# Where a recurrence's products of state and query are summed: one reduction per two steps on VectorE, or a tree of five additions per four steps on GpSimd

## The chip, the cores and the metric

The kernel runs on one core of a Trainium2 chip. The metric is the device time of one execution in microseconds. The core has five engines that run their own instruction streams and meet only through semaphores: TensorE (PE in the rows), VectorE (DVE), ScalarE (ACT), GpSimd (POOL) and SyncE (SP), which issues the DMA transfers.

## The reference, cut to what matters

The program is a stack of six attention and feed-forward layers (its result halved and added), a recurrent layer, and the same stack again. The change is in the recurrent layer. For 2 sequences of 1024 steps and 8 heads it keeps a 32 x 32 state S per sequence and head:

```python
def step(S, inp):
    k, v, q, beta = inp
    kn = k / (norm(k) + 1e-6)
    delta = v - einsum('bhij,bhj->bhi', S, kn)
    S = tanh(beta[..., None] * S + delta[..., None] * kn[..., None, :])
    Sq = einsum('bhij,bhj->bhi', S, q)
    out = Sq * silu(Sq)
    return (S, out)
```

`Sq` of a step isn't needed by any later step: only the output uses it, after the last step. The line of `Sq` is a product of 32 elements with 32 and their sum.

## The kernel before, in words

The 128 partitions hold 4 heads x 32 rows i of the state; the other dimension that is not time is the group g, 4 of them (2 sequences x 2 groups of heads). So a step's state is a tile of 128 partitions x 4 groups x 32 columns, and time has to go step by step. A loop of 128 iterations (`R_ITERS`) does 8 steps (`UNROLL`) each; a half (`BLOCK`) is 4 steps, a pair (`PAIR`) 2.

In a step, for each group:

- VectorE, `delta` (L1116): previous state (`hist`, in SBUF) times the key row (in PSUM, put there by TensorE), times one over beta, accumulated over 33 columns into `nd`. The trace shows a DVE_READ_ACCUMULATOR with each.
- VectorE, `argument` (L1123): key times `nd` plus the previous state, into `arg`.
- ScalarE (L888): tanh of beta times `arg`, into `hist[:, s, g]`, which is a ring of 8 steps.

VectorE's order is written out by hand so that no group waits for its own result: delta of group g+1 stands between delta and argument of group g, and delta of the next step's group 0 stands ahead of argument of this step's group 3. I call one delta and one argument a couple; a step has four.

GpSimd multiplies the new state by the queries, one instruction for all four groups of a step (L493, 128x128, into `qprod`), and copies beta and its inverse for the next half ahead of time (L477, L478, at steps 0 and 4 of an iteration). VectorE sums the products of two steps at a time (`query_sum`, L1129, a TENSOR_REDUCE of 128x256 to 128x8, at the even steps, `LAG` = 4 steps late), into `sq`. TensorE spreads the keys of the next iteration into four PSUM banks (L702, L705), from rows that SyncE loads with five DMAs an iteration (L373, L375).

What each engine waits for: `delta` for `state` (tanh of its group one step before); `argument` for `rdve` (its delta); tanh for `arg_ready`; GpSimd's product for `state`; `query_sum` for `qp_ready`; VectorE at step 1, 3, 5, 7 for `k_spread` and at steps 3 and 7 for `betas_ready`, ahead of the delta of the next step; ScalarE at steps 0 and 4 for `qp_ready` (the products that read the ring's old states must be done); SyncE for `k_spread` and `qp_ready` before it loads the next keys and queries. After the loop ScalarE takes a sigmoid of `sq` (L894), VectorE two products and TensorE the output projection.

GpSimd also works in the feed-forward stack. One of its instructions there is of use below, because it is an addition over 16 short rows (L431: 16 heads, 32 of every 64 columns; the profile calls it 128x512):

```python
for a in (0, h):
    ins = pool.tensor_tensor(dst[:, :, a:a + h], dst[:, :, a:a + h], src[:, :, h - a:DH - a], ALU.add)
```

L439 there is one product over 1024 columns.

## Time and profile before

| | before |
|---|---|
| time, median of 3 runs | 5266.52 us (5263.51 to 5277.69) |
| time of the profiled execution | 5261.41 us |
| its span, first to last instruction | 5259.2 us |
| VectorE busy | 4815.1 us (92%) |
| ScalarE busy | 3658.5 us (70%) |
| GpSimd busy | 2408.1 us (46%) |
| recurrence loop | 1912 to about 3450 us of the span |

The profiled execution lies 5.1 us below the median. The rows give start and length in microseconds, and a group's idle time with what ended it. The lengths of neighbouring rows of an engine can overlap (a `delta` of 0.24 us has the next instruction start 0.16 us behind it), so how fast an engine goes is read from the distance between starts, which is called pitch here.

### The profile page before, as it was taken

The page shows a single profiled execution, that of the slowest core. Times are in us where ns is not written, and L with a number is a line of the kernel's source. Part 1 is how long each engine was busy: PE and PEld are TensorE (multiplying, and loading weights), DVE is VectorE, ACT ScalarE, POOL GpSimd, SP SyncE. Part 2 cuts the span into 40 slices and gives each one's busy share as a digit, 9 for nine tenths or more (in the row PEclk, how much of TensorE's full clock was granted, in tenths as well). Part 3 has the DMA queues.
Part 4 walks back from the last instruction along what each step waited for, and adds up shares of the span by engine and source line. Part 5 has one row for each costly group of instructions (what it writes and reads, how often), then busy time and mean ns, then how long its engine had stood idle before and what let it go on. Part 6 is the DMA issues. An engine that isn't in the chain of part 4 may idle for free.

```text
span 5259.2 us, 199963 instructions
## 1 busy us (share of the span) xinstructions
PE 4265.1 (81%) x63995; PEld 2884.1 (55%) x63995; DVE 4815.1 (92%) x18292; ACT 3658.5 (70%) x8092; POOL 2408.1 (46%) x3045
## 2 busy tenths in 40 slices
PE   6999999999999735555555555559999999999998
PEld 4666666666666413333333333336666666666666
DVE  7999989998999679999999999968999899989998
ACT  4666666666666548888888888846666666666665
POOL 4555545554555113333333333325555555555554
PEclk9999999999999855555555555579999999999999
DMA  4333332433343121111111111113343333333332
GB/s 133 96 105 92 100 101 80 113 96 109 88 108 96 34 56 45 45 45 45 45 45 45 45 44 44 44 54 99 96 113 91 101 96 109 91 106 96 101 96 76
DMA packets 236247, 424.10 MB, mean 81 GB/s; under 512 B 66522, under 2 KB 89904, under 8 KB 234356
## 3 DMA queue, kind: packets, MB, share of 16 engines
q1 hardware_dynamic: 236148, 422.63, 28.8%
q8 instruction: 80, 1.31, 0.1%
q14 instruction: 19, 0.16, 0.0%
HBM read 313.20 MB, written 109.31 MB: 80 GB/s over the span
## 4 chain that ended last, share of the span: by engine, by line
DVE 34%; PE 13%; issue 12%; DVEq 2%; ACT 2%; POOL 1%; POOLq 0%; ACTq 0%
DVE arena L1116 15%; DVE arena L1123 5%; DVE arena L972 4%; PE psM L619 3%; PE psX L602 2%; DVE arena L997 2%; PE rings L541 2%; DVE arena L980 2%; DVE arena L1004 2%; DVE arena L1006 2%; PE psM L654 1%; PE rings L552 1%; PE rings L584 1%; POOL arena L493 1%; PE psM L645 1%
## 5 line engine op out<-in xcount | busy, mean ns | idle before, releaser
L888 ACT ACTIVATE arena<-arena 128x32 f32<-128x32 f32 x4096 | 1318.7, 322 | 263.2 <-DVE arena L1123 242.7
L431 POOL TENSOR_TENSOR arena<-arena 128x512 f32<-128x512 f32 x796 | 995.2, 1279 | 851.5 <-DVE arena L972 843.2
L541 PE MATMUL rings<-wqkv,arena 128*128 (+1 forms) x2400 | 1155.2, 611 | 10.0 <-ACT xres L765 7.5
L972 DVE TENSOR_TENSOR arena<-rings,rope_tab 128x512 f32<-128x512 f32 x1600 | 993.4, 683 | 160.1 <-ACT arena L786 159.8
L439 POOL TENSOR_TENSOR arena<-arena 128x1024 f32<-128x1024 f32 x392 | 742.6, 1905 | 766.3 <-DVE arena L945 766.0
L765 ACT ACTIVATE arena<-rings 128x512 f32<-128x512 f32 x815 | 447.5, 599 | 602.2 <-PE rings L552 384.4
L493 POOL TENSOR_TENSOR arena<-arena 128x128 f32<-128x128 f32 x1024 | 442.2, 432 | 645.2 <-ACT arena L888 635.9
L786 ACT ACTIVATE arena<-rings 128x512 f32<-128x512 f32 x800 | 478.3, 598 | 353.7 <-PE rings L541 342.9
L702 PE MATMUL rings<-arena 4*128 (+1 forms) x516 | 313.3, 709 | 394.5 <-DMA arena<-kq_dram 378.0
L541 PEld LDWEIGHTS rings<-wqkv,arena 128*128 128x128 f32 x2400 | 415.5, 192 | 375.2 <-issue 350.1
L702 PE MATMUL psM<-arena 4*128 (+1 forms) x516 | 312.6, 707 | 301.4 <-DVE arena L1123 301.4
L1116 DVE SCALAR_TENSOR_TENSOR arena<-arena,rings 128x33 f32<-128x33 f32 x2049 | 493.7, 241 | 17.2 <-DVEq L1136 1.0
L1123 DVE SCALAR_TENSOR_TENSOR arena<-rings,arena 128x32 f32<-128x32 f32 x2048 | 507.4, 248 | 0.0
L1123 DVE SCALAR_TENSOR_TENSOR arena<-psM,arena 128x32 f32<-128x32 f32 x2048 | 505.5, 247 | 0.0
L1116 DVE SCALAR_TENSOR_TENSOR arena<-arena,psM 128x33 f32<-128x33 f32 x2048 | 490.0, 239 | 0.0
L980 DVE TENSOR_REDUCE arena<-arena 128x16 f32<-128x1024 f32 x400 | 475.1, 1206 | 7.6 <-ACT arena L786 7.6
L602 PEld LDWEIGHTS psX<-arena 64*64 64x64 f32 x25088 | 391.5, 135 | 117.8 <-issue 117.8
L602 PE MATMUL psX<-arena 64*64 64x32 f32 x25088 | 408.4, 220 | 41.2 <-issue 13.9
L552 PE MATMUL rings<-ident,arena 128*128 128x128 f32 x3136 | 413.5, 275 | 19.8 <-POOL arena L439 17.3
L552 PEld LDWEIGHTS rings<-ident,arena 128*128 128x128 f32 x3136 | 360.2, 141 | 63.0 <-POOL arena L439 18.9
L619 PE MATMUL psM<-arena,wo 128*128 128x256 f32 x1536 | 358.2, 387 | 19.7 <-issue 11.0
L702 PEld LDWEIGHTS rings<-arena 4*128 4x128 f32 x516 | 128.2, 307 | 410.0 <-issue 372.3
(130 smaller groups left out, 7496.4 us busy)
## 6 DMA issues: line engine op xcount, KB each, us to landing
arena<-v_dram SPq DMA_DIRECT2D x784, 256.0 KB, 4.4
v_dram<-v_al SPq DMA_DIRECT2D x198, 512.0 KB, 2.8
arena<-kq_dram SPq DMA_DIRECT2D x516, 128.0 KB, 2.5
wqkv<-in_ffn_Wqkv SPq DMA_DIRECT2D x13, 1536.0 KB
wo<-in_ffn_Wo SPq DMA_DIRECT2D x52, 128.0 KB
w<-in_ffn_W SPq DMA_DIRECT2D x13, 341.0 KB
kq_dram<-arena SPq DMA_DIRECT2D x64, 64.0 KB, 2.0
arena<-kq_dram SPq DMA_DIRECT2D x129, 16.0 KB
```

The costliest lines, as they stand in the source:

```text
L431: ins = pool.tensor_tensor(dst[:, :, a:a + h], dst[:, :, a:a + h], src[:, :, h - a:DH - a], ALU.add)
L439: pool.tensor_tensor(z, z, rn[:, at:at + HEADS].unsqueeze(2).broadcast_to([P, HEADS, DH]), ALU.mult).then_inc(done[f"nrm_{'qk'[t]}", b], 1)
L541: pe.matmul(bank if name != "v" else bank.rearrange("p (k d) -> p k d", d=DH), xs[:, b, :], w, start=True, stop=True).then_inc(done[name, ...
L552: ins = pe.transpose(bank[:, j * P:(j + 1) * P], turned[:, b, at:at + P], ident[:, :])
L602: ins = pe.matmul(psX[odd * DH:(odd + 1) * DH, at:at + WIN], v_win[e * DH:(e + 1) * DH, b, w, k * DH:(k + 1) * DH], pT[e * DH:(e + 1) * DH ...
L619: ins = pe.matmul(y_ps, wo[:, half, c, :], oT[:, c, :, :], start=(c == 0), stop=(c == PAIRS - 1))
L702: pe.matmul(key_banks[k][:, :, 0:RN], spread[:, :], kq_in[:, bass.ds(it % 2, 1), k * PAIR * STEP:(k + 1) * PAIR * STEP], start=True, stop= ...
L888: act.activation(hist[:, s, g, 0:RN], arg[:, g, :], ACT.Tanh, scale=betas[:, s // BLOCK, 0, s % BLOCK, g:g + 1]).then_inc(state, 1)
L972: ins = dv.tensor_tensor(dst[:, b, at:at + BANK].rearrange("p (h d) -> p h d", d=DH), src, tab, ALU.mult)
L980: dv.tensor_reduce(ss[:, at:at + HEADS], squares[:, b, t * INNER:(t + 1) * INNER].rearrange("p (h d) -> p h d", d=DH), AX_X, ALU.add).then ...
L1116: dv.scalar_tensor_tensor(out=spent[:, g, :], in0=hist[:, (s - 1) % UNROLL, g, :], scalar=betas[:, s // BLOCK, 1, s % BLOCK, g:g + 1], in1 ...
L1123: dv.scalar_tensor_tensor(out=arg[:, g, :], in0=key(s, g, RN), scalar=nd[:, g:g + 1], in1=hist[:, (s - 1) % UNROLL, g, 0:RN], op0=ALU.mult ...
```

## The change: what it does

VectorE no longer sums. After the fourth product of a half, GpSimd waits for its own products (`qp_ready`), then adds in place: columns 0 to 15 and 16 to 31 of each of 16 rows (4 steps x 4 groups), then 8 and 8, 4 and 4, 2 and 2, each but the first behind a wait for the one before (`halved`), and at last column 0 and column 1 into `sq`, which loses its four leading rows. `sq_ready` now counts halves, and is waited for by GpSimd itself ahead of the first product of a half. The four memsets of `qprod` ahead of the loop become one increment of the semaphore. The products, the copies, the state update and the DMAs are the same.

```diff
--- before.py
+++ after.py
@@ -193,8 +193,7 @@
         nt_r = prep([P, 3, SLOTS // 2 * RH])
         kq_in = loop([4, 2, UNROLL * GR * RN])
         queries = loop([P, 2, UNROLL, GR, RN])
-        SQ_0 = LAG
-        sq = loop([P, SQ_0 + T, GR])
+        sq = loop([P, T, GR])
         hist = loop([P, UNROLL, GR, RN + 1])
         spent = loop([P, GR, RN + 1])
         nd = loop([P, GR])
@@ -235,6 +234,7 @@
         k_spread = sem("k_spread")
         beta_inverted = sem("beta_inverted")
         qp_ready = sem("qp_ready")
+        halved = sem("halved")
         sq_ready = sem("sq_ready")
         state = sem("state")
         arg_ready = sem("arg_ready")
@@ -289,6 +289,7 @@
         PAIRS_N = UNROLL // PAIR
         STEP = GR * RN
         S_0 = 2 + GR
+        HALVINGS = 4
 
         N_PIECES = [3, SLOTS // 4, SLOTS // 4, RG * SLOTS // 4, RG * SLOTS // 4, SLOTS]
         PIECE = [sum(N_PIECES[:n]) for n in range(len(N_PIECES) + 1)]
@@ -468,14 +469,26 @@
                 pool.memset(hist[:, :, :, 0:RN], 0.0).then_inc(state, 1)
                 pool.memset(hist[:, :, :, RN:RN + 1], 1.0).then_inc(state, 1)
 
-                for s in range(LAG):
-                    pool.memset(qprod[:, UNROLL - LAG + s, :, :], 0.0).then_inc(qp_ready, 1)
+                pool.sem_inc(qp_ready, LAG)
+                pool.sem_inc(sq_ready, START)
 
                 def betas_of(it, hb):
 
                     at = bass.ds(it * UNROLL + hb * BLOCK, BLOCK)
                     pool.tensor_copy(betas[:, hb, 0, :, :], beta[:, at, :]).then_inc(betas_ready, 1)
                     pool.tensor_copy(betas[:, hb, 1, :, :], beta_inv[:, at, :]).then_inc(betas_ready, 1)
+
+                def sums(it, hb):
+
+                    z = qprod[:, hb * BLOCK:(hb + 1) * BLOCK, :, :]
+                    pool.wait_ge(qp_ready, it * UNROLL + (hb * BLOCK + BLOCK + START + LAG))
+                    n = RN // 2
+                    while n > 1:
+                        pool.tensor_tensor(z[:, :, :, 0:n], z[:, :, :, 0:n], z[:, :, :, n:2 * n], ALU.add).then_inc(halved, 1)
+                        n //= 2
+                        pool.wait_ge(halved, it * (HALVES * HALVINGS) + (hb * HALVINGS + HALVINGS - (n.bit_length() - 1)))
+                    pool.tensor_tensor(sq[:, bass.ds(it * UNROLL + (hb * BLOCK), BLOCK), :], z[:, :, :, 0], z[:, :, :, 1],
+                                       ALU.add).then_inc(sq_ready, 1)
 
                 pool.wait_ge(beta_inverted, 2)
                 betas_of(0, 0)
@@ -488,11 +501,13 @@
                             betas_of(it, 1)
                         if s == BLOCK:
                             betas_of((it + 1) % R_ITERS, 0)
-                        if s % PAIR == 0:
-                            pool.wait_ge(sq_ready, it * PAIRS_N + (s // PAIR + 1 - (UNROLL - LAG) // PAIR + 1))
+                        if s % BLOCK == 0:
+                            pool.wait_ge(sq_ready, it * HALVES + (s // BLOCK + START))
                         pool.tensor_tensor(qprod[:, s, :, :], hist[:, s, :, 0:RN],
                                            queries[:, bass.ds(it % 2, 1), s, :, :].squeeze(1),
                                            ALU.mult).then_inc(qp_ready, 1)
+                        if s % BLOCK == BLOCK - 1:
+                            sums(it, s // BLOCK)
 
             for ph in range(phases):
                 if ph:
@@ -722,7 +737,7 @@
                     bank = (psX, psR)[slot // (SLOTS // 2)]
                     at = slot % (SLOTS // 2) * DIM
                     for g in range(RG):
-                        ins = pe.matmul(bank[:, at:at + DIM], sq[:, SQ_0 + ps * P:SQ_0 + (ps + 1) * P, b * RG + g],
+                        ins = pe.matmul(bank[:, at:at + DIM], sq[:, ps * P:(ps + 1) * P, b * RG + g],
                                         w_t[:, 9 + g, :], start=(g == 0), stop=(g == RG - 1))
                 ins.then_inc(cell_y, 1)
 
@@ -887,11 +902,11 @@
                             act.wait_ge(arg_ready, it * (GR * UNROLL) + (GR * s + g + 1 + START))
                             act.activation(hist[:, s, g, 0:RN], arg[:, g, :], ACT.Tanh,
                                            scale=betas[:, s // BLOCK, 0, s % BLOCK, g:g + 1]).then_inc(state, 1)
-                act.wait_ge(sq_ready, (T + LAG) // PAIR)
+                act.wait_ge(sq_ready, R_ITERS * HALVES + START)
                 act.wait_ge(in_kq, 16 * (R_ITERS + 1))
                 act.wait_ge(in_q, 64 * (R_ITERS + 1))
                 act.wait_ge(k_spread, PAIRS_N * (R_ITERS + 1))
-                act.activation(gate, sq[:, SQ_0:, :], ACT.Sigmoid).then_inc(gate_r, 1)
+                act.activation(gate, sq[:, :, :], ACT.Sigmoid).then_inc(gate_r, 1)
 
             begin(act, ACT_ORDER)
             act.wait_ge(consts, CONSTS)
@@ -1124,12 +1139,6 @@
                                             in1=hist[:, (s - 1) % UNROLL, g, 0:RN],
                                             op0=ALU.mult, op1=ALU.add).then_inc(arg_ready, 1)
 
-                def query_sum(rows, s):
-
-                    dv.tensor_reduce(sq[:, rows, :].rearrange("p t g -> p (t g)"),
-                                     qprod[:, s:s + PAIR, :, :].rearrange("p t g j -> p (t g) j"),
-                                     AX_X, ALU.add).then_inc(sq_ready, 1)
-
                 dv.wait_ge(state, 2)
                 dv.wait_ge(k_spread, 1)
                 dv.wait_ge(betas_ready, 2)
@@ -1145,23 +1154,17 @@
                         argument(s, 1, at + 2)
                         delta(s, 3, st + 4)
                         argument(s, 2, at + 3)
-                        if s % PAIR == 0:
-                            dv.wait_ge(qp_ready, it * UNROLL + (s + PAIR + START))
-                            query_sum(bass.ds(it * UNROLL + s, PAIR), (s - LAG) % UNROLL)
                         if s % PAIR == PAIR - 1:
                             dv.wait_ge(k_spread, it * PAIRS_N + (s // PAIR + 2))
                         if s % BLOCK == BLOCK - 1:
                             dv.wait_ge(betas_ready, it * (2 * HALVES) + (2 * (s // BLOCK) + 4))
                         delta((s + 1) % UNROLL, 0, st + per + 1)
                         argument(s, 3, at + 4)
-                for s in range(0, LAG, PAIR):
-                    dv.wait_ge(qp_ready, T + s + PAIR + START)
-                    query_sum(slice(T + s, T + s + PAIR), (s - LAG) % UNROLL)
-                dv.wait_ge(sq_ready, (T + LAG) // PAIR)
+                dv.wait_ge(sq_ready, R_ITERS * HALVES + START)
                 base += per * T + 1
                 per = 0
                 chain[0], chain[1] = base, 0
-                g1, s1 = gate.rearrange("p t g -> p (t g)"), sq[:, SQ_0:, :].rearrange("p t g -> p (t g)")
+                g1, s1 = gate.rearrange("p t g -> p (t g)"), sq[:, :, :].rearrange("p t g -> p (t g)")
                 dv.wait_ge(gate_r, 1)
                 link(dv.tensor_tensor(g1, g1, s1, ALU.mult))
                 dv.tensor_tensor(s1, g1, s1, ALU.mult).then_inc(cell, 1)
```

On VectorE, the start of the loop's body (step 0; L1116 and L1131 are `delta`, L1123 and L1138 `argument`, L1129 `query_sum`). Before:

```order
L1116 SCALAR_TENSOR_TENSOR arena<-arena,rings 128x33 [waits state]
L1122 REGISTER_ALU
L1123 SCALAR_TENSOR_TENSOR arena<-rings,arena 128x32 [waits rdve]
L1149 ISA
L1129 ISA [waits qp_ready]
L1129 TENSOR_REDUCE arena<-arena 128x8
L1115 REGISTER_ALU
L1116 SCALAR_TENSOR_TENSOR arena<-arena,rings 128x33 [waits state]
```

The same place now:

```order
L1131 SCALAR_TENSOR_TENSOR arena<-arena,rings 128x33 [waits state]
L1137 REGISTER_ALU
L1138 SCALAR_TENSOR_TENSOR arena<-rings,arena 128x32 [waits rdve]
L1130 REGISTER_ALU
L1131 SCALAR_TENSOR_TENSOR arena<-arena,rings 128x33 [waits state]
```

The reduction, its wait for GpSimd and its two register instructions are gone; the order of all other VectorE instructions of the loop is unchanged.

On GpSimd, the end of the first half and the start of the second (L493 and L506 are the product, L477 and L478 the first copy of betas, L478 and L479 the second). Before:

```order
L493 ISA [waits state]
L493 TENSOR_TENSOR arena<-arena 128x128
L485 REGISTER_ALU
L477 ISA [waits state]
L477 REGISTER_ALU
L477 COPY arena<-arena 128x16
L478 ISA
L478 COPY arena<-arena 128x16
L492 REGISTER_ALU
L493 ISA [waits sq_ready]
L493 TENSOR_TENSOR arena<-arena 128x128
```

The same place now, from the last product of the half to the wait ahead of the first copy:

```order
L506 TENSOR_TENSOR arena<-arena 128x128
L484 REGISTER_ALU
L487 TENSOR_TENSOR arena<-arena 128x16x16 [waits qp_ready]
L489 REGISTER_ALU
L487 TENSOR_TENSOR arena<-arena 128x16x8 [waits halved]
L489 REGISTER_ALU
L487 TENSOR_TENSOR arena<-arena 128x16x4 [waits halved]
L489 REGISTER_ALU
L487 TENSOR_TENSOR arena<-arena 128x16x2 [waits halved]
L490 ISA [waits halved]
L490 TENSOR_TENSOR arena<-arena 128x16
L498 REGISTER_ALU
```

Behind these rows come L478 to L506 as L477 to L493 before. So the five additions stand between the last product of a half and the copies of betas for the next one, which VectorE waits for.

## Rows read from the trace of the kernel before

**Rows 1.** The page: busy time, and VectorE's line of 40 slices.

```profile
PE 4265.1 (81%) x63995; PEld 2884.1 (55%) x63995; DVE 4815.1 (92%) x18292; ACT 3658.5 (70%) x8092; POOL 2408.1 (46%) x3045
...
DVE  7999989998999679999999999968999899989998
```

**Rows 2.** Busy time by stretch: one loop iteration, then the whole loop.

```profile
2500.89:2512.91 12.02, 6.88 (x16) 3.99 (x16) 11.89 (x101) 10.30 (x33) 4.11 (x12) 0.50 0.15 45
1912.00:3452.00 1540.00, 881.31 (x2048) 510.81 (x2048) 1522.88 (x12802) 1318.75 (x4096) 527.42 (x1538) 0.50 0.15 45
```

**Rows 3.** Groups of instructions, 2000 to 3000 us (busy us, mean ns | idle).

```profile
L888 ACT ACTIVATE arena<-arena 128x32 f32<-128x32 f32 x2663 | 857.4, 322 | 142.9 <-DVE arena L1123 129.6
L1116 DVE SCALAR_TENSOR_TENSOR arena<-arena,rings 128x33 f32<-128x33 f32 x1332 | 320.9, 241 | 10.5
L493 POOL TENSOR_TENSOR arena<-arena 128x128 f32<-128x128 f32 x666 | 287.6, 432 | 420.0 <-ACT arena L888 414.0
L1129 DVE TENSOR_REDUCE arena<-arena 128x256 f32 x333 | 136.2, 409 | 0.0
```

**Rows 4.** Timeline, two steps between sums: start us, length us, engine, line.

```profile
2501.88 0.41 DVE L1129 TENSOR_REDUCE arena<-arena 128x256 f32 x1
2502.21 0.24 DVE L1116 SCALAR_TENSOR_TENSOR arena<-arena,rings 128x33 f32<-128x33 f32 x1
2502.66 2.62 ACT L888 ACTIVATE arena<-arena 128x32 f32<-128x32 f32 x8 [0.33 <-DVE arena L1123]
...
2502.70 0.25 DVE L1123 SCALAR_TENSOR_TENSOR arena<-rings,arena 128x32 f32<-128x32 f32 x1
...
2503.52 0.24 DVE L1116 SCALAR_TENSOR_TENSOR arena<-arena,rings 128x33 f32<-128x33 f32 x1
...
2504.83 0.41 DVE L1129 TENSOR_REDUCE arena<-arena 128x256 f32 x1
```

**Rows 5.** Timeline at the end of one iteration and the start of the next.

```profile
2499.81 1.31 ACT L888 ACTIVATE arena<-arena 128x32 f32<-128x32 f32 x4
...
2500.35 0.24 DVE L1116 SCALAR_TENSOR_TENSOR arena<-arena,rings 128x33 f32<-128x33 f32 x1
...
2500.51 0.25 DVE L1123 SCALAR_TENSOR_TENSOR arena<-psM,arena 128x32 f32<-128x32 f32 x1
2500.89 0.25 DVE L1116 SCALAR_TENSOR_TENSOR arena<-arena,rings 128x33 f32<-128x33 f32 x1
...
2501.29 0.43 POOL L493 TENSOR_TENSOR arena<-arena 128x128 f32<-128x128 f32 x1 [0.80 <-ACT arena L888]
```

**Rows 6.** Timeline: GpSimd's copies and product, and the DMAs' way to TensorE.

```profile
2503.26 0.20 POOL L477 COPY arena<-arena 128x16 f32 x1 [1.54 <-ACT arena L888]
2503.29 0.27 SPq L373 DMA_DIRECT2D arena<-kq_dram  x1
...
2503.66 0.43 POOL L493 TENSOR_TENSOR arena<-arena 128x128 f32<-128x128 f32 x1
...
2505.41 1.21 PE L702 MATMUL rings<-arena 4*128 x2 [2.76 <-DMA arena<-kq_dram]
```

**Rows 7.** The page's GpSimd group, then single lines: ns least/median/most.

```profile
L431 POOL TENSOR_TENSOR arena<-arena 128x512 f32<-128x512 f32 x796 | 995.2, 1279 | 851.5 <-DVE arena L972 843.2
...
L493 POOL TENSOR_TENSOR arena<-arena x1024: 427/432/438, 1914.7 to 3450.8; 128x128 f32<-128x128 f32 x171
...
L1116 DVE SCALAR_TENSOR_TENSOR arena<-arena,rings x2049: 230/241/249, 1911.6 to 3449.9; 128x33 f32<-128x33 f32 x187
```

**Rows 8.** Timeline: a GpSimd instruction released by VectorE.

```profile
998.35 0.23 DVE L945 SCALAR_TENSOR_TENSOR arena<-nt 128x64 f32<-128x64 f32 x1
...
998.65 1.90 POOL L439 TENSOR_TENSOR arena<-arena 128x1024 f32<-128x1024 f32 x1 [7.71 <-DVE arena L945]
```

**Rows 9.** Timeline behind the loop's last step.

```profile
3450.81 0.43 POOL L493 TENSOR_TENSOR arena<-arena 128x128 f32<-128x128 f32 x1 [0.80 <-ACT arena L888]
...
3452.28 3.62 ACT L894 ACTIVATE arena<-arena 128x4096 f32<-128x4096 f32 x1 [1.65 <-PE psM L705]
```

## The prediction, on record before the changed kernel ran

> **What bounds the kernel now.** First the page: VectorE is the busiest engine and is at nine tenths or more through all slices of the recurrence, where the other engines are not [rows 1]. Then the busy time of that stretch: in 1540 us of loop VectorE is busy 1523, ScalarE 1319, GpSimd 527; one iteration of 8 steps takes 12.02 us [rows 2]. Then the groups: ScalarE's tanh has 142.9 us of idle time in 1000, ended by VectorE's `argument`; GpSimd's product waits for ScalarE; in front of the sums there is no idle time at all, so they never wait for GpSimd's products [rows 3]. So the loop goes at VectorE's pace, and the timeline gives that pace. From the delta behind one sum to the next sum eight couples take 2504.83 - 2502.21 = 2.62 us, 0.3275 each; a sum holds the queue for 2502.21 - 2501.88 = 0.33 us, less than its 0.41 of length because the tail overlaps [rows 4]. At the loop's end argument and next delta are 0.38 apart where half a couple is 0.16: the branch costs 0.22 [rows 5]. The iteration is then 32 x 0.3275 + 4 x 0.33 + 0.22 = 10.48 + 1.32 + 0.22 = 12.02 us, the number of [rows 2]. Nothing is left over for a wait.
>
> **What goes.** Four sums an iteration, 128 iterations: 512 x 0.33 = 169 us, if nothing else takes their place. Three things could, in the order of what is late next.
>
> ScalarE. Its eight tanh in a row take 2.62 us, just VectorE's pace, and then it is idle for 0.33, just the sum [rows 4]. Had it been slower than VectorE by itself, part of that idle time would have gone on catching up. So it can do 0.3275 a tanh, and its mean length of 322 ns [rows 3] is the least that I would ask of it. What the trace can't show is a loop without these pauses; ScalarE's own branch now hides behind VectorE's 0.22, and it still will. Bounds for an iteration: 32 x 0.322 + 0.22 = 10.52 if VectorE turns out to have followed ScalarE, and 10.70 + 0.22 = 10.92 if both branches come in a row. I take 10.70, the number that VectorE's rows give.
>
> The way round: delta, argument, tanh, next delta of the same group. Argument at 2502.70 ends at 2502.95, its tanh is the second of the run from 2502.66 and ends at 2503.31, and the delta that needs it starts at 2503.52 [rows 4]. No sum stands between, so this is the way round as it will be, with 0.21 us from tanh to delta. I can't tell how much of the 0.21 is signal time, but the pace holds with it.
>
> GpSimd. Added for every half, 256 times: five additions with a wait ahead of each; the products and copies stay. Same operation, same engine: 128 columns take 432 ns, 512 take 1279 [rows 7], so 2.21 ns a column on 150 ns. 256, 128, 64, 32 and 16 columns come to 715 + 432 + 291 + 220 + 185 = 1843 ns. A wait costs 0.07 us from VectorE's end to GpSimd's start (998.58 to 998.65) [rows 8] and 0.17 from ScalarE's (tanh ends at 2501.12, product at 2501.29), with a register instruction between [rows 5]. The trace shows no wait of GpSimd for itself; I take 0.10 and the tree is 2.35 us. Bounds: the four small ones at the pitch of a copy, 0.13 [rows 6], the first at 0.43, waits of 0.07 make 1.3; the first at 1.279, the others at 0.432, waits of 0.17 make 3.9. The value goes by the line through two rows of the same operation, which lie on both sides of 256 columns.
>
> The half's load is 4 x 0.43 for products, 0.40 from first copy to product [rows 6], and 2.35: 4.5 us, where the half will be 5.24 (the one with the branch 5.46). It fits. The order matters too, since the additions now delay the copies of betas. Count from the end of the half's last tanh: product from 0.17 to 0.60, tree to 2.95, both copies (0.13 + 0.20, and up to 0.28 for the waits ahead) to at most 3.6. VectorE asks for them at the next half's end, ahead of a delta that stands 0.77 before the last tanh's end (2500.35 against 2501.12) [rows 5]: 5.24 - 0.77 = 4.47. That leaves 0.9 us. After that three products can be made up before the fourth is due. ScalarE's wait for the products that read the old states is four steps behind and not near. The wait of the first product for `sq_ready` lies behind the copies.
>
> The rest. Keys: DMA issued at 2503.29, TensorE starts at 2505.41, 4.5 us into the iteration [rows 6, 5]; the keys are asked for at its end, at 10.7. TensorE is busy 6.88 us of the iteration [rows 2] and keeps up; its granted clock, 0.50 (1.2 GHz) here, I leave as it is. The memsets ahead of the loop are at most 4 x 0.43 and stand before a wait for VectorE: nothing. Behind the loop the last product ends at 3451.24 and the sigmoid starts at 3452.28, held by TensorE [rows 9]; with the tree it starts at about 3451.24 + 2.35 + 0.1 = 3453.7, 1.4 later. The two last sums were under TensorE's cover.
>
> **Sum.** 5261.4 - 169 + 1.4 = 5094 us for the profiled execution. Medians lie 5.1 above that execution, so 5099 for the median.
>
> **A rule against it.** The product L493 shows 427 to 438 ns over all 1024, though VectorE is never idle beside it, and VectorE's delta 230 to 249 ns, though GpSimd is at work in a third of the time [rows 7, 2]: neither holds the other up. The Trainium skill, "Perfetto Trace Analysis", Optimizing Scalar/DVE Operations, says of moving work between GpSimd and VectorE that, for a shared SBUF port, it "might not help"; "SBUF — State Buffer", Who interferes with whom, narrows that to VectorE instructions with two SBUF inputs. Both tensor operands of the loop's VectorE instructions are one in SBUF and one in PSUM, and by the second page nothing happens. The trace agrees so far, at a third of the load.
>
> **Rivals.**
>
> GpSimd sets the pace. If the short additions cost nearly the 128-column price or the waits go to 0.17 and over, the tree is 3.3 to 3.9 us and the half 1.72 + 0.40 + tree = 5.4 to 6.0. In the middle, 5.7 for 6.01 now: 256 x 0.31 = 79 us gained, 5188. For it: nothing in the trace is shorter than 0.43 with two inputs. Against: copies of 16 columns take 0.20. 11 in 100.
>
> ScalarE or the way round takes part of the gain: without pauses small delays add up, the iteration is 10.9 to 11.4, the time 5125 to 5190. 8 in 100.
>
> The tree is priced by the row, not the column: slower. L431 has 16 rows in 1279 ns, and each addition has 16 rows. If that length were its rows', the tree is 5 x 1.28 + 0.85 = 7.2 us, the half 9.4, and 256 x 3.4 = 860 us are added: 6125. It decides from a tree of 3.9 us on. Against: 128 columns in 4 rows take 432 [rows 7]; and GpSimd's 1024 columns take 1.90 [rows 8], from which 1.64 ns a column follow, so that L431's 12 further rows are left at most (1279 - 432 - 384 x 1.64) / 12 = 18 ns each. 4 in 100. The Trainium skill, "GPSIMD Engine Reference", Performance pitfalls for Q7 kernels, has a price per read command of 102 cycles; if each row were one, 85 ns a row by its clock, which by my estimate from that page would put 1.4 us on each addition. L431 with 16 rows in 1279 ns leaves no room for that.
>
> VectorE and GpSimd do get in each other's way once GpSimd works 85% of the time: slower, or no gain. A couple may grow by 1.32 / 32 = 0.041 us before all is lost; by 0.05 the iteration is 12.3 and the time 5304. Against it the least and most of [rows 7]. 4 in 100.
>
> **Chances.** Forecast 72, GpSimd's pace 11, ScalarE or the way round 8, rows 4, port 4, something else 1. A measurement can tell 0.3%, some 16 us, from no change. Faster: 72 + 11 + 8 = 0.91; slower 0.07; the same 0.02. The forecast's own range is 5080 (near the 10.52 bound: 128 x 0.18 = 23 less) to 5125 (10.92: 28 more). The range goes on to 5180 and takes in most of the second rival and half of the first.
>
> **What would show it.** In the profile after: iteration 10.70 us and loop 1370; couple still 0.3275; tanh's idle time down from 142.9 us to some 20 in 1000 (the branch, 0.22 in 10.7); no idle time on VectorE but the branch; additions of about 0.71, 0.43, 0.29, 0.22, 0.19; GpSimd idle before the fourth product of a half by some 0.5 us. Idle time of VectorE at steps 4 and 0, released by GpSimd's copies, would mean the first rival; deltas beyond 249 ns the port; tanh back to back without any idle time ScalarE.

## The result, and the profile after

The changed kernel takes 5102.0 us (median of 4 runs, 5090.2 to 5112.1), the kernel before, run beside it on the same chip, 5266.4 us (4 runs). The ratio is 0.9683, with a 95% interval of 0.9656 to 0.971. The forecast was 5099. The profiled execution took 5096.8 us where the sum had 5094. Single runs of one kernel scatter by more than these 3 us, so that closeness is partly luck; the loop's length below is the better test. Run again beside the later experiments, the same kernel gave 5109.5 (5 runs, 5096.5 to 5114.8) and a ratio of 0.9696 (0.9683 to 0.9709).

First the page of the kernel after, against [rows 1]:

```profile
PE 4271.5 (84%) x63995; PEld 2886.0 (57%) x63995; DVE 4647.6 (91%) x17778; ACT 3656.7 (72%) x8092; POOL 2895.9 (57%) x4321
...
DVE  7999989998999849999999999869999899989998
```

VectorE has 514 instructions and 168 us less, GpSimd 1276 instructions and 488 us more. VectorE is still the fullest engine of the loop. The line numbers have moved: `delta` is L1131 now, `argument` L1138, the tanh L903, the product L506, the four halvings L487, the last addition of the tree L490, the two copies L478 and L479, the sigmoid L909.

One iteration of 8 steps and then the loop, by engine, against [rows 2] (elapsed us, then busy us of PE, PEld, VectorE, ScalarE and GpSimd; the granted clock is the third number from the end):

```profile
2508.66:2519.37 10.71, 6.88 (x16) 3.99 (x16) 10.59 (x97) 10.31 (x33) 7.94 (x22) 0.50 0.18 51
1919.10:3290.50 1371.40, 879.51 (x2044) 509.60 (x2044) 1355.33 (x12290) 1318.63 (x4096) 1013.68 (x2810) 0.50 0.18 50
```

An iteration went from 12.02 to 10.71 us (10.70 forecast) and its VectorE rows from 101 to 97: four reductions gone. From the first `delta` to the last (least and most start of that line) the loop took 1538.3 us before, 1911.6 to 3449.9 in [rows 7], and takes 1370.9 now, 1919.1 to 3290.0 below. These 167.4 us are 512 sums of 0.327.

The pace and the one break in it, from the timeline of VectorE and ScalarE at a turn of the loop:

```profile
2508.29 0.24 DVE L1138 SCALAR_TENSOR_TENSOR arena<-psM,arena 128x32 f32<-128x32 f32 x1
2508.66 0.25 DVE L1131 SCALAR_TENSOR_TENSOR arena<-arena,rings 128x33 f32<-128x33 f32 x1
...
2509.11 10.49 ACT L903 ACTIVATE arena<-arena 128x32 f32<-128x32 f32 x32 [0.23 <-DVE arena L1138]
...
2519.37 0.25 DVE L1131 SCALAR_TENSOR_TENSOR arena<-arena,rings 128x33 f32<-128x33 f32 x1
```

From `argument` at 2508.29 to the next `delta` at 2508.66 lie 0.37 us, where inside the body 0.16 lie: the branch, as in [rows 5]. ScalarE's 32 tanh of an iteration now stand as one run of 10.49 us, 0.328 apart, and its only larger pause is the 0.23 that it inherits from VectorE's branch. The pauses of 0.33 ahead of every eighth tanh in [rows 4] are gone.

GpSimd from the end of one tree to the end of the next half, from its timeline, against [rows 6]:

```profile
2501.07 0.21 POOL L490 TENSOR_TENSOR arena<-arena 128x16 f32 x1 [0.18 <-POOL arena L487]
2501.72 0.20 POOL L478 COPY arena<-arena 128x16 f32 x1 [0.44 <-ACT arena L903]
...
2502.13 1.20 POOL L506 TENSOR_TENSOR arena<-arena 128x128 f32<-128x128 f32 x3
2503.81 0.43 POOL L506 TENSOR_TENSOR arena<-arena 128x128 f32<-128x128 f32 x1 [0.48 <-ACT arena L903]
2504.32 2.03 POOL L487 TENSOR_TENSOR arena<-arena 128x256 f32<-128x256 f32 x4
2506.55 0.21 POOL L490 TENSOR_TENSOR arena<-arena 128x16 f32 x1 [0.20 <-POOL arena L487]
2506.86 0.20 POOL L478 COPY arena<-arena 128x16 f32 x1
2506.99 0.20 POOL L479 COPY arena<-arena 128x16 f32 x1
2507.21 1.21 POOL L506 TENSOR_TENSOR arena<-arena 128x128 f32<-128x128 f32 x3
2509.06 0.43 POOL L506 TENSOR_TENSOR arena<-arena 128x128 f32<-128x128 f32 x1 [0.64 <-ACT arena L903]
```

After the tree and the copies three products are made up in one go. Then GpSimd waits 0.64 us for the fourth (0.48 in the other half): the spare time that was forecast as some 0.5. The copies end at 2507.19. The `delta` that reads them starts at 2508.12, undelayed, so 0.93 us lie between; 0.9 were forecast. In the half whose tree is followed by GpSimd's own loop turn the copies end at 2502.06 and their `delta` starts at 2502.88: 0.82.

The additions by form over the loop, and the groups of tanh and product in the same 1000 us as [rows 3] (busy us, mean ns | idle before, what ended it):

```profile
L487 POOL TENSOR_TENSOR arena<-arena 128x256 f32<-128x256 f32 x255 | 185.0, 725 | 19.9
L487 POOL TENSOR_TENSOR arena<-arena 128x128 f32<-128x128 f32 x255 | 123.8, 486 | 20.0
L487 POOL TENSOR_TENSOR arena<-arena 128x64 f32<-128x64 f32 x255 | 81.2, 318 | 20.0
L487 POOL TENSOR_TENSOR arena<-arena 128x32 f32<-128x32 f32 x255 | 67.5, 265 | 20.0
L490 POOL TENSOR_TENSOR arena<-arena 128x16 f32 x255 | 54.7, 214 | 48.9 <-POOL arena L487 48.9
...
L903 ACT ACTIVATE arena<-arena 128x32 f32<-128x32 f32 x2989 | 962.5, 322 | 37.9 <-DVE arena L1138 20.9
L506 POOL TENSOR_TENSOR arena<-arena 128x128 f32<-128x128 f32 x746 | 304.5, 429 | 114.5 <-ACT arena L903 105.3
```

Last, the range of `delta` and of the product over the loop (ns least/median/most), and what stands behind the last step, against [rows 7] and [rows 9]:

```profile
L1131 DVE SCALAR_TENSOR_TENSOR arena<-arena,rings x2049: 226/239/249, 1919.1 to 3290.0; 128x33 f32<-128x33 f32 x187
L506 POOL TENSOR_TENSOR arena<-arena x1024: 422/428/441, 1921.9 to 3291.0; 128x128 f32<-128x128 f32 x171
...
3290.98 0.43 POOL L506 TENSOR_TENSOR arena<-arena 128x128 f32<-128x128 f32 x1 [0.65 <-ACT arena L903]
...
3293.94 3.62 ACT L909 ACTIVATE arena<-arena 128x4096 f32<-128x4096 f32 x1 [3.13 <-POOL arena L490]
```

From last product to sigmoid 2.96 us now, 1.47 before: 1.5 more, and GpSimd's tree is what releases it.

The loop and the tail give -167.4 + 1.5 us; the profiled executions differ by 164.6. The loop of after begins 7.5 us later (1919.1 against 1911.6), in layers that the change doesn't touch, and the layers behind it are some 6 us shorter. In the kernels of this study, all with the same code there, the loop begins anywhere from 1911.6 to 1923.9. So the loop's own length, read from `delta`'s first and last start, is the sharper measure of what an edit in it does, and it stands beside each time below.

### The profile page after: what moved, and what is told of

Read it like the earlier page. It is cut to its first block, busy times and chain, and to the rows that moved or that the text cites. A ratio compares the mean times of both kernels' runs of the same rounds, so it can differ in the third digit from the quotient of the medians.

```text
span 5094.8 us, 200855 instructions
## 1 busy us (share of the span) xinstructions
PE 4271.5 (84%) x63995; PEld 2886.0 (57%) x63995; DVE 4647.6 (91%) x17778; ACT 3656.7 (72%) x8092; POOL 2895.9 (57%) x4321
## 4 chain that ended last, share of the span: by engine, by line
DVE 37%; PE 13%; issue 10%; DVEq 2%; ACT 1%; POOL 0%; ACTq 0%; POOLq 0%
DVE arena L1131 17%; DVE arena L1138 6%; DVE arena L987 4%; PE psM L634 3%; PE psX L617 2%; DVE arena L1012 2%; DVE arena L995 2%; DVE arena L1019 2%; PE rings L556 2%; DVE arena L1021 2%; PE psM L669 1%; PE rings L567 1%; PE rings L599 1%; PE psM L660 1%; DVEq L1130 1%
## 5 line engine op out<-in xcount | busy, mean ns | idle before, releaser
L903 ACT ACTIVATE arena<-arena 128x32 f32<-128x32 f32 x4096 | 1318.9, 322 | 95.7 <-DVE arena L1138 72.2
L506 POOL TENSOR_TENSOR arena<-arena 128x128 f32<-128x128 f32 x1024 | 418.1, 429 | 158.6 <-ACT arena L903 146.0
L487 POOL TENSOR_TENSOR arena<-arena 128x256 f32<-128x256 f32 (+3 forms) x1024 | 459.3, 449 | 80.2
L1131 DVE SCALAR_TENSOR_TENSOR arena<-arena,rings 128x33 f32<-128x33 f32 x2049 | 488.1, 238 | 17.0 <-DVEq L1145 1.0
L1138 DVE SCALAR_TENSOR_TENSOR arena<-rings,arena 128x32 f32<-128x32 f32 x2048 | 502.0, 245 | 0.0
L1138 DVE SCALAR_TENSOR_TENSOR arena<-psM,arena 128x32 f32<-128x32 f32 x2048 | 498.3, 243 | 0.0
L1131 DVE SCALAR_TENSOR_TENSOR arena<-arena,psM 128x33 f32<-128x33 f32 x2048 | 483.1, 236 | 0.0
```

The costliest lines, as they stand in the source:

```text
L903: act.activation(hist[:, s, g, 0:RN], arg[:, g, :], ACT.Tanh, scale=betas[:, s // BLOCK, 0, s % BLOCK, g:g + 1]).then_inc(state, 1)
L1131: dv.scalar_tensor_tensor(out=spent[:, g, :], in0=hist[:, (s - 1) % UNROLL, g, :], scalar=betas[:, s // BLOCK, 1, s % BLOCK, g:g + 1], in1 ...
L1138: dv.scalar_tensor_tensor(out=arg[:, g, :], in0=key(s, g, RN), scalar=nd[:, g:g + 1], in1=hist[:, (s - 1) % UNROLL, g, 0:RN], op0=ALU.mult ...
```

## Experiments

**The tree left out.** Edit, to the kernel after: the four halvings go, the last addition stays. So the outputs `sq` lack 30 of the 32 terms of each sum.

```
-                    n = RN // 2
-                    while n > 1:
-                        pool.tensor_tensor(z[:, :, :, 0:n], ..., ALU.add).then_inc(halved, 1)
-                        n //= 2
-                        pool.wait_ge(halved, ...)
```

> The changed kernel without its four halving additions: GpSimd adds only columns 0 and 1 of each row, so the sums are left out in substance. Theory (VectorE's own queue sets the loop, the tree lies wholly beside it): an iteration stays at 10.70 us, only the tail behind the loop is some 2 us shorter, 5100 us within noise of the changed kernel's 5102. Rival (the tree's reads cost VectorE or ScalarE something that the gain hides): a couple drops below 0.3275 us and the time below 5090.

Measured: 5102.1 us, ratio 0.9687 (0.9668 to 0.9706); loop 1371.3 us, with the tree 1370.9. `delta` has a median of 240 ns without the tree's halvings and 239 with them. GpSimd's work costs nothing here: neither its queue nor a shared path to memory sets the end.

**Tree and sum both.** Edit, to the kernel after: on VectorE, where the old sum stood, a reduction of the same size over constant data into a scratch tile, with no wait.

```
+                        if s % PAIR == 0:
+                            dv.tensor_reduce(junk, beta[:, 0:PAIR * RN, :]..., AX_X, ALU.add)
```

> The changed kernel, with the tree on GpSimd, and again a reduction of 128x256 on VectorE at every even step (over other data, its result unused, no wait for GpSimd). Theory: 512 x 0.33 = 169 us come back and nothing else, an iteration of 12.02 us, about 5268 us, the time of the kernel before. Rival (the gain came from the waits and semaphores that went with the sum, not from the queue time): less than half comes back, under 5190. Rival (GpSimd and VectorE hold each other up): more than the kernel before, over 5280.

Measured: 5273.3 us, ratio 1.0008 (0.9997 to 1.0019); loop 1538.0 us, before 1538.3. The groups of this kernel, 2000 to 3000 us:

```profile
L904 ACT ACTIVATE arena<-arena 128x32 f32<-128x32 f32 x2664 | 857.8, 322 | 142.5 <-DVE arena L1139 129.4
...
L1159 DVE TENSOR_REDUCE arena<-arena 128x8 f32<-128x256 f32 x333 | 135.6, 407 | 0.0
```

Both are the rows of before to within 1 us [rows 3]. With the reduction back in the queue the whole gain is gone, though nothing waits for it. So the gain is VectorE's queue time and nothing else that these runs can resolve.

**How much more GpSimd bears.** Edit, to the kernel after: behind each tree one (then two, then five) further additions of 128 columns on cells that are read no more, each with the tree's kind of wait behind it.

```
+                    for n in range(1):
+                        pool.tensor_tensor(z[:, :, :, RN // 2:RN // 2 + 8], ..., ALU.add).then_inc(extra, 1)
+                        pool.wait_ge(extra, it * (HALVES * 1) + (hb * 1 + n + 1))
```

> The changed kernel with one more addition of 128 columns and its own wait behind each tree, on columns no longer used: 0.43 + 0.08 = 0.51 us more on GpSimd for each half, 1.02 an iteration. GpSimd's idle time ahead of the fourth product of a half is now 0.48 and 0.64 us in turn, 1.12 an iteration. Theory: it fits, 5102 us, the idle times fall to about 0 and 0.13. Rival (the order binds before the load does: copies of betas come too late for VectorE): VectorE gets idle time at steps 3 or 7 and the time rises by 10 us or more. Rival port: deltas and arguments of VectorE get longer.

> The same with two more additions behind each tree: 2.04 us an iteration against 1.12 of idle time. Theory: GpSimd now sets the pace, 10.70 + 0.92 = 11.62 us an iteration, 118 us more, 5220 us; VectorE waits. If GpSimd had more room than its idle time shows: 5102 to 5150. If its lateness cost more than its load (copies late for VectorE, which then starts late): over 5260.

> The changed kernel with five more additions of 128 columns behind each tree, each with its wait. With two more the iteration was 12.05 us, and the second of them cost 0.56 us. Theory (GpSimd's load alone sets the pace from there on): 12.05 + 2 x 3 x 0.56 = 15.4 us an iteration, 5278 + 430 = 5708 us. Rival (late copies let VectorE's and GpSimd's waits add up): over 5750.

Measured: one, 5129.4 us, ratio 0.9736 (0.9719 to 0.9752), loop 1398.7; a miss, it was expected to be free. Two, 5278.0, ratio 1.0021 (1.0009 to 1.0032), loop 1541.7; a miss too, 5220 were expected. Five, 5727.6 (2 runs), ratio 1.0876, loop 1989.9; close to the 5708 expected. Timeline of the kernel with one:

```profile
2506.92 0.21 POOL L491 TENSOR_TENSOR arena<-arena 128x16 f32 x1 [0.20 <-POOL arena L488]
2507.09 0.48 POOL L494 TENSOR_TENSOR arena<-arena 128x128 f32<-128x128 f32 x1
2507.94 0.20 POOL L479 COPY arena<-arena 128x16 f32 x1 [0.37 <-ACT arena L907]
2508.07 0.20 POOL L480 COPY arena<-arena 128x16 f32 x1
2508.29 1.60 POOL L510 TENSOR_TENSOR arena<-arena 128x128 f32<-128x128 f32 x4
2508.39 0.25 DVE L1135 SCALAR_TENSOR_TENSOR arena<-arena,rings 128x33 f32<-128x33 f32 x1
```

The profile's `<-ACT` ahead of the copy is the inference for a wait that was long fulfilled; what ended here is the wait for the extra addition. From the last tree addition to the copy it is 1.02 us, where after has 0.31: 0.71 for an addition of 0.48. The four products now come in one run, so GpSimd is never idle but for its own waits. And the copies end at 2508.27, 0.12 ahead of the `delta` that needs them: that `delta` is one that comes late. Against after, an iteration has three longer distances on VectorE: 0.07 and 0.05 at the two deltas behind the copies, and 0.10 at its turn (0.47 from `argument` to `delta`, 0.37 in after). For the last no run shows a cause.

The numbers close as a load of GpSimd. Four products in one run take 1.60 us, so they start 0.39 apart. In after the fourth product starts 0.51 and 0.68 later than that (2503.81 where 2502.13 + 3 x 0.39 = 2503.30; 2509.06 where 2508.38), so GpSimd's queue needs 10.71 - 1.19 = 9.52 us an iteration. With one addition more a half the iteration is 10.94 (products start at 2497.35 and 2508.29), so (10.94 - 9.52) / 2 = 0.71 for each addition, as in the timeline. That the addition would cost 0.51 was the error of the expectation. With two it is 1541.7 / 128 = 12.04: 0.55 for the second. With five it is 15.55: 0.58 for each further one. The kernel with two also shows the sign that the prediction named for this case, VectorE idle until the copies (us in 1000, times, longest):

```profile
DVE arena L1135 <- POOL arena L480: 87.9, 166, 0.6
```

**The same addition, its wait later.** Edit: as with one, but nothing waits directly behind the addition; one wait an iteration stands behind the next copies, ahead of the product of step 4.

```
+                        pool.tensor_tensor(z[:, :, :, RN // 2:RN // 2 + 8], ..., ALU.add).then_inc(extra, 1)
...
+                            if s:
+                                pool.wait_ge(extra, it * HALVES + s // BLOCK)
```

> As the run with one more addition of 128 columns, but GpSimd doesn't wait for that addition ahead of the copies of betas; it waits for it four steps later. Theory (GpSimd pays for a wait for itself with the whole length of the instruction and the time to get the next ones going, and for an addition without such a wait with less than its length): GpSimd's load falls below VectorE's 10.70 us and the time is 5102 to 5108 us. Rival (the addition itself costs 0.6 us and more): 5129 as with the wait.

Measured: 5102.8 us, ratio 0.9689 (0.9674 to 0.9704), loop 1371.3: free, as expected. Its timeline, the half with GpSimd's turn first:

```profile
2501.99 0.22 POOL L491 TENSOR_TENSOR arena<-arena 128x16 f32 x1 [0.18 <-POOL arena L488]
2502.17 0.49 POOL L494 TENSOR_TENSOR arena<-arena 128x128 f32<-128x128 f32 x1
2502.68 0.20 POOL L479 COPY arena<-arena 128x16 f32 x1
...
2507.39 0.22 POOL L491 TENSOR_TENSOR arena<-arena 128x16 f32 x1 [0.20 <-POOL arena L488]
2507.57 0.49 POOL L494 TENSOR_TENSOR arena<-arena 128x128 f32<-128x128 f32 x1
2508.00 0.20 POOL L479 COPY arena<-arena 128x16 f32 x1
...
2509.99 0.43 POOL L511 TENSOR_TENSOR arena<-arena 128x128 f32<-128x128 f32 x1 [0.46 <-ACT arena L908]
```

The copy comes 0.43 behind the addition, not 0.85. The idle time ahead of the fourth product shrank from 0.48 and 0.64 to 0.35 and 0.46, by 0.15 a half. So of the 0.71 that the waited-for addition took, some 0.55 were the waiting and not the adding. The two halves differ. From the tree's last addition to the copy it is 0.69 us in the half with the turn, where after has 0.65, and 0.61 in the other, where after has 0.31: beside the turn the addition of 0.49 is nearly free, elsewhere it takes 0.30. That the turn's register and branch work runs while the addition is still under way is the reading of these rows, not a separate test.

**VectorE's instructions halved in width.** Edit, to the kernel after: `delta` and `argument` over 16 columns where they had 33 and 32; the other columns of the state are left out of both, so the outputs are others. (`arg` is set to zero once ahead of the loop.)

```
-                                            ... in1=key(s, g, RN + 1),
+                                            ... in1=key(s, g, RN // 2),
```

> The changed kernel with VectorE's delta and argument over 16 columns in place of 33 and 32 (half of the state's columns are left out there), everything else over all columns. This makes VectorE quicker than now and shows what is next. Theory A (ScalarE is next and needs 0.322 us a tanh, its mean length): the iteration is 32 x 0.322 + 0.23 = 10.53 us, 22 us less, 5080. Theory B (ScalarE needs 0.3275, VectorE and ScalarE are equal): 10.70, 5102. Theory C (ScalarE had room): VectorE sets the pace with a couple of about 0.30 us, 9.8 us or the load of GpSimd, 9.6: under 5000.

Measured: 4973.3 us, ratio 0.9437 (0.942 to 0.9455); loop 1244.7. One iteration, by engine, the tanh that opens it, and the page's row of all tanh:

```profile
2508.40:2518.12 9.72, 6.81 (x17) 3.99 (x16) 9.48 (x97) 9.42 (x33) 7.94 (x23) 0.50 0.20 56
...
2508.40 3.84 ACT L903 ACTIVATE arena<-arena 128x32 f32<-128x32 f32 x13 [0.30 <-DVE arena L1140]
...
L903 ACT ACTIVATE arena<-arena 128x32 f32<-128x32 f32 x4096 | 1206.6, 322 | 81.4 <-DVE arena L1140 81.2
```

ScalarE's 32 tanh take 9.42 us of it, 0.294 each, and 0.30 it is idle, though each row of tanh has its 322 ns. So the length of a row isn't the least distance of two: what [rows 3] gave as 322 was no floor. VectorE's couple went from 0.3275 to 0.294 us with 33 columns fewer in it, 1.0 ns a column. VectorE still sets the pace within the body, since ScalarE has a whole pause at the turn, released by VectorE. That turn costs more than before, 0.31 us (0.46 from `argument` to `delta`, 0.15 inside the body) where after has 0.21; why stays open. At 9.72 us GpSimd, which needs 9.52, is nearly full: its four products take 1.67 and 1.74 us in a run, where 1.60 would be without any wait. Whether ScalarE can go below 0.294 no run here shows.

**One sum per half on VectorE.** Edit, to the kernel before: the sums over 512 columns every four steps in place of 256 every two, everything else as before.

```
-                        if s % PAIR == 0:
-                            dv.wait_ge(qp_ready, it * UNROLL + (s + PAIR + START))
+                        if s % BLOCK == 0:
+                            dv.wait_ge(qp_ready, it * UNROLL + (s + BLOCK + START))
```

> The kernel before, with VectorE's sums taken once a half over 128x512 in place of twice over 128x256; GpSimd only multiplies, as before. With 33 columns less a couple went from 0.3275 to 0.2943 us, so a column costs VectorE 1.0 ns; a sum of 256 columns is 0.33 us, of 512 then 0.59. Theory: 256 x (0.66 - 0.59) = 18 us less than before, 5248 us: the instruction count is a small part, the columns must go. Rival (an instruction costs VectorE more than its columns): 5200 or less.

Measured: 5279.5 us, ratio 1.0024 (1.0011 to 1.0038); loop 1557.1 us, 19 more than before. A miss: fewer and larger sums were expected to gain. Its two sums of an iteration, with the `delta` behind each:

```profile
2501.56 0.25 DVE L1123 SCALAR_TENSOR_TENSOR arena<-psM,arena 128x32 f32<-128x32 f32 x1
2501.96 0.69 DVE L1129 TENSOR_REDUCE arena<-arena 128x512 f32 x1 [0.15 <-POOL arena L493]
2502.57 0.24 DVE L1116 SCALAR_TENSOR_TENSOR arena<-arena,psM 128x33 f32<-128x33 f32 x1
...
2507.86 0.25 DVE L1123 SCALAR_TENSOR_TENSOR arena<-rings,arena 128x32 f32<-128x32 f32 x1
2508.04 0.69 DVE L1129 TENSOR_REDUCE arena<-arena 128x512 f32 x1
2508.64 0.24 DVE L1116 SCALAR_TENSOR_TENSOR arena<-arena,rings 128x33 f32<-128x33 f32 x1
```

A sum holds the queue for 0.60 to 0.61 us where two small ones held it for 0.66, so 0.05 is saved a half. The 256 further columns take 0.27, 1.05 ns each, and that leaves 0.06 of a small sum's 0.33 that isn't columns. And one of the two now waits. It needs four products, the last of which GpSimd has just made, and starts 0.40 behind `argument`; the other starts 0.18 behind. VectorE's instructions in the body follow each other at 0.16, so the sums start 0.24 + 0.02 = 0.26 late in all, and the sums themselves are 0.11 shorter: an iteration longer by 0.15, and 19 / 128 = 0.15 were measured. Only 0.15 of the 0.24 are shown as waiting for the product; what the rest is stays open.

**Turns of the loop.** Edits, to the kernel after: the bodies of VectorE's loop, then of VectorE's and ScalarE's, written out twice; then both four times (32 steps a turn).

```
-                with dv.Fori(0, R_ITERS) as it:
+                with dv.Fori(0, R_ITERS // 2) as it2:
+                    for twin in range(2):
+                        it = it2 * 2 + twin
```

> The changed kernel once more, on the chip of the two runs that follow, as their measure: 5102 us within 0.2%, 10.70 us an iteration.

> The changed kernel with VectorE's loop alone run 64 times over 16 steps, so it branches half as often. Its branch costs 0.22 us an iteration of 8 steps. Theory (only VectorE's queue counts; the branches of ScalarE and GpSimd hide): 64 x 0.22 = 14 us less than the changed kernel, 5088 us. Rival (ScalarE's own branch is as long and only hid behind VectorE's): nothing gained, 5102, ScalarE idle as before and now released by its own queue.

> The same, with ScalarE's loop also over 16 steps. Theory: as with VectorE's alone, 5088. Rival (ScalarE's branch counts where VectorE's is gone): 5088 here but 5102 with VectorE's loop alone.

> VectorE's and ScalarE's loops over 32 steps, 32 times. Theory (a branch costs 0.22 us, wherever it stands): the loop is 96 x 0.22 = 21 us shorter than the changed kernel's 1371 us, 1350, and 7 us shorter than with 16 steps; 5080 us. Rival (the longer code costs more to bring in than the branches): the loop at 1358 us or more.

Measured, with the kernel after unchanged beside the first two of them:

| kernel | us | ratio (95%) | loop us |
|---|---|---|---|
| after, unchanged | 5109.5 | 0.9696 (0.9683 to 0.9709) | 1370.5 |
| VectorE twice | 5090.8 | 0.9669 (0.9656 to 0.9683) | 1357.7 |
| VectorE and ScalarE twice | 5083.6 | 0.966 (0.9647 to 0.9673) | 1357.6 |
| both four times | 5177.0 | 0.9831 (0.9816 to 0.9846) | 1446.6 |

Written out twice, 64 turns of 0.21 us go: that is 13.4, and 1370.5 - 1357.7 = 12.8 were measured. That ScalarE's loop does the same adds nothing to the loop: its branch hides behind VectorE's, as the prediction took it. The medians fell by more, 18.7 and 25.9 us; what goes beyond 12.8 lies outside the loop, and so do the 7 us between the two, and no run here explains it. Written out four times was a miss: a loop of 1350 us was expected, 21 shorter than after's, and it is 76 longer. The timeline of VectorE at a turn:

```profile
2500.15 0.25 DVE L1140 SCALAR_TENSOR_TENSOR arena<-psM,arena 128x32 f32<-128x32 f32 x1
...
2503.09 0.25 DVE L1133 SCALAR_TENSOR_TENSOR arena<-arena,rings 128x33 f32<-128x33 f32 x1 [2.70 <-issue]
```

and the waits over the loop and the queue that brings instructions (transfers, MB; 19 and 0.16 in before and after, 21 and 0.17 with VectorE's body twice, 22 and 0.18 with both):

```profile
DVE arena L1133 <- issue: 84.8, 31, 2.9
...
q14 instruction: 242, 1.98, 0.1%
```

At each of 31 turns VectorE stands for 2.7 us and waits for nothing that the profile shows, 84.8 us in all. Against the loop written twice 89 us are lost (1446.6 - 1357.6). The 31 turns, at 2.8 us and more beyond the usual step, make up some 74 of them once the 13.4 of that loop's own 64 turns are taken off. The rest is in five shorter stops of each body, at distances of 0.23 to 0.31 where 0.16 is usual: some 0.5 us a body, 16 in all, and their cause was not looked for. The transfers of instructions, 220 more, seven for each turn, suggest that the longer body is brought in again at every turn. That is argued from the count; no run separates it from other costs of the long body, or VectorE's loop from ScalarE's. Between 16 steps and 32 the limit was not looked for.

## Why the prediction was right

**What goes.** 512 x 0.33 = 169 us; 167.4 measured. The reading behind it held: no idle time ahead of the sums, so VectorE's queue is the loop. The reduction put back (loop 1538.0) and the tree taken out (1371.3) show it from both sides. The couple stayed at 0.328, the branch at 0.21.

**ScalarE.** The value taken (10.70, VectorE's pace) was right. Its lower bound was not: 32 x 0.322 + 0.22 = 10.52 treated a row's length as the least distance, and the narrow kernel has 0.294. The sum did not use it, only the range. The sign given for the tanh's idle time, "some 20 in 1000", was mis-stated too: it counts the branch alone. 20.9 us are released by VectorE at the turn, as said, but the group has 37.9, since 10.71 - 32 x 0.322 = 0.40 an iteration, or 38 in 1000, is what is left between rows 322 ns long at a pitch of 328.

**GpSimd.** The tree was forecast at 2.35 us and takes 2.52: from the end of the fourth product (2503.81 + 0.43 = 2504.24) to the end of the last addition (2506.55 + 0.21 = 2506.76). The line through 432 and 1279 ns gave 715, 432, 291, 220, 185 ns; measured 725, 486, 318, 265, 214. So the additions cost 0.165 more together, most of it in the three of 128, 64 and 32 columns, and the waits are the 0.10 each that was taken, on average (0.08 for each of the first four, by the idle time of their groups, 0.18 to 0.20 for the last). Neither end of the range (1.3 and 3.9) was near; the line was.

The half's load was forecast at 4.47 us, so 8.94 an iteration; it is 9.52. Two times 0.17 more are the tree, products at 0.39 apart instead of 0.43 take some back, and 0.34 are a term that was left out: GpSimd turns its loop too. The first copy starts 0.31 behind the last addition in one half (2506.55 to 2506.86) and 0.65 in the other, the one with the turn (2501.07 to 2501.72). That difference of 0.34, put down to the turn, was nowhere in the sum. It cost nothing, since the half had room.

The spare time of the copies came out near the forecast (0.93 and 0.82 for 0.9). The kernels with more additions show what it is worth: the late `delta` starts 0.12 behind the copy's end, and a short addition with its own wait takes 0.71 of the queue, not 0.48 + 0.1. The rival in which GpSimd sets the pace was thus nearer than its 11 in 100 sounds: a tree longer by 0.60 us a half (1.19 / 2), that is one of 3.1, is where the gain begins to shrink, and with two more additions all of it was gone. The prediction had put the loss of the whole gain at a tree of 3.9; two additions more are 2.5 + 0.71 + 0.55 = 3.8, so that bound was well placed.

**The port.** At 74% of the loop busy on GpSimd, `delta` has 226 to 249 ns and the product 422 to 441, as at 34% [rows 7]; and without the halvings, with GpSimd at 42% (574.5 us of 1368, in the kernel with the tree left out), `delta` has 228 to 250, no less. So neither holds the other up here. The Trainium skill cautions in "Perfetto Trace Analysis", Optimizing Scalar/DVE Operations, that moving work between VectorE and GpSimd might not help; in this kernel it helped by 3.2%. The Trainium skill, "SBUF — State Buffer", Who interferes with whom, has a VectorE instruction with at most one SBUF input, outside the 2-port perf modes, not contend with GpSimd. The loop's two have one tensor operand in SBUF and one in PSUM, and their lengths agree with that; a VectorE instruction of the other kind stands nowhere in this loop, so the page's other half isn't tested.

**The row price.** Five additions of 16 rows take 2.5 us, not 7.2: the slower rival falls with every row of the tree.

**The rest.** The tail took 1.5 for 1.4. TensorE kept up (6.88 us of the iteration, at a granted clock of 0.50 as before), and no wait for the keys showed on VectorE.

## What to carry to other kernels

Where one engine's queue is the loop, what a moved instruction returns is its pitch in that queue, not its length, and putting an equal, idle instruction back is the cheapest proof. On the engine that takes the work, add up the queue (durations, own waits, and its own loop turn) against the period; the spare time is the idle time before what it waits for, and a dependent instruction costs its wait as well, so do not spend that spare time by durations. Write a loop's body out twice if its turn shows on the bounding engine, and look at the instruction queue before going further.

## What the runs showed of the hardware that was not expected

- A short GpSimd addition that the next instruction waits for cost 0.55 to 0.71 us of its queue at 486 ns of length; the same addition with its wait later took only 0.15 on average, 0.04 beside the loop's turn and 0.30 elsewhere.
- ScalarE's 128x32 tanh has 322 ns in the profiles, and in the narrow kernel it starts every 0.294 us.
- VectorE's couple loses 1.0 ns a column; the rest of its 0.3275 us, by estimate from these two widths some 0.26 for two instructions, doesn't depend on width. A 512-column sum takes 0.60 of queue, two of 256 take 0.66.
- A loop body of 32 steps (384 VectorE rows in the trace) has VectorE stop for 2.7 us at each turn, with 242 instruction transfers; bodies of 8 and 16 steps don't, with 19 to 22.
- GpSimd's turn of a loop takes 0.34 us, VectorE's 0.21, and 0.31 in the narrow kernel and in the one with one addition more.
